# Two of four head groups normalised as features by queries, with row transfers in place of transposes

### What is the reference?

```python
q, k, v = heads(x @ wq), heads(x @ wk), heads(x @ wv)      # 16 heads of 16
q, k = rope(q), rope(k)
scores = einsum('hbqd,hbkd->hbqk', q, k) / sqrt(16)
attn = softmax(where(causal, scores, -inf), axis=-1)
o = einsum('hbqk,hbkd->hbqd', attn, v).transpose(1, 2, 0, 3).reshape(b, s, 256)
x = layernorm(x + o @ wo)
h = relu(s0 * (concatenate([x, -x]) @ sign(k0))) * 2       # 1024 features
h = relu(s1 * (h @ sign(k1))) * 2                          # 1024 features
x = layernorm(x + s2 * (h @ sign(k2)))
```

### Which lines change?

For groups 0 and 1 (DIRECT = 2, features 0 to 127) the transposes and the division by queries go. Instead SyncE spreads the four rows of sums over 128 partitions x 32 elements, VectorE inverts them (unit 4 of the next group), SyncE stores them to HBM and reads them back, each row to 32 partitions x 1024, VectorE multiplies o_t by them (unit 7), and four transfers pack the 64 rows of output into attn_t0. Groups 2 and 3 go as before; out_project turns one half of the features back instead of both. The multiplication writes to a buffer of the rotation (rope) of the next batch, which therefore waits for the packing. ScalarE's copy of the next group waits for the multiplication. The units in which the maxima are made stay as they were, but those of unit 4 are no longer held for normalise.

```diff
@@ -112,6 +112,10 @@
 OT_UNIT, SPLIT_UNIT = 3, 6
 
 
+DIRECT = 2
+RECIP_UNIT, TIMES_UNIT = 4, 7
+
+
 def shares(total, weights):
 
     sums = [sum(weights[:i]) for i in range(len(weights) + 1)]
...
@@ -204,12 +208,19 @@
         w0_diff = bits[:, 14 * F:18 * F].bitcast(F16).rearrange("p (c n) -> p c n", c=NC)
         k2_u8 = bits[:, 12 * F:14 * F].rearrange("p (c n) -> p c n", c=8)
         o_t = sb("o_t", [P, S], F32)
-        attn = sb("attn", [P, T, D], F32)
-        attn_t = region[:, 0:NC * S].rearrange("p (c n) -> p c n", c=NC)
+        attn = sb("attn", [P, T, P], F32)
+        attn_t0 = sb("attn_t0", [P, S], F32)
+        attn_t1 = region[:, 0:S]
+        attn_t = (attn_t0, attn_t1)
+
+
+        o_scaled, recip_rows = swapped, turned
+        sums = sb("sums", [P, S // 32], F32)
+        sums_inv = sb("sums_inv", [P, S // 32], F32)
 
 
         attn_flat = attn[:, :, :].rearrange("p t d -> p (t d)")
-        turn_bufs = ((swapped, turned, rest), (attn_flat[:, 0:S], attn_flat[:, S:2 * S], o_t[:, :]))
+        turn_bufs = ((swapped, turned, rest), (attn_flat, attn_t0[:, :], o_t[:, :]))
         x1_hi = sb("x1_hi", [P, NC, S], F16)
         x1_lo = sb("x1_lo", [P, NC, S], F16)
         y = sb("y", [P, 4, D], F32)
...
@@ -376,6 +388,29 @@
                 for r in range(3):
                     sp.dma_start(q_st[KR + r:KR + r + 1, STACK_OF[g], :, :].rearrange("p j (t n) -> p (j t) n", n=P),
                                  m_parts[:, r, :]).then_inc(m_rows, 16)
+
+            def load_sums(b, g):
+
+                sp.wait_ge(o_copied, b * 8 + 2 * g + 2)
+                sp.sem_inc(sp_passed, 1)
+                sp.dma_start(sums[:, :], o_t[HD:P:32, :].rearrange("p (c n) -> p c n", n=32)).then_inc(sums_in, 16)
+
+            def spread_inverses(b, g):
+
+                sp.wait_ge(recip_done, b * 4 + g + 1)
+                sp.sem_inc(sp_passed, 1)
+                sp.dma_start(sums_hbm[g].rearrange("j (c n) -> (j c) n", n=32), sums_inv[:, :]).then_inc(inv_stored, 16)
+                sp.wait_ge(inv_stored, (b * DIRECT + g + 1) * 16)
+                sp.sem_inc(sp_passed, 1)
+                sp.dma_start(recip_rows, sums_hbm[g].unsqueeze(1).to_broadcast([HG, 32, S])).then_inc(inv_in, 16)
+
+            def pack(b, g):
+
+                sp.wait_ge(normed, b * 4 + g + 1)
+                sp.sem_inc(sp_passed, 1)
+                for j in range(HG):
+                    sp.dma_start(attn_t0[HD * (HG * g + j):HD * (HG * g + j + 1), :],
+                                 o_scaled[32 * j:32 * j + HD, :]).then_inc(packed, 16)
 
             def load_x(b):
 
...
@@ -416,8 +451,14 @@
                 stack(b, 3)
                 if not last:
                     load_xt(b + 1, f)
+                load_sums(b, 0)
                 max_rows(b, 2)
+                spread_inverses(b, 0)
+                pack(b, 0)
+                load_sums(b, 1)
+                spread_inverses(b, 1)
                 max_rows(b, 3)
+                pack(b, 1)
                 if not last:
                     store_parts(b + 1, 0)
                     store_parts(b + 1, 1)
...
@@ -643,7 +684,7 @@
                 for g in range(G):
                     for u in range(NU):
                         n = (MX_AT if f is not None else MX_AT_FIRST)[NU * g + u]
-                        ot = u == OT_UNIT and g > 0
+                        ot = u == OT_UNIT and g > DIRECT
                         if g == G - 1 and u == 0 and not last:
 
                             project_qk(b + 1, 0, 0)
...
@@ -653,9 +694,7 @@
                             scores_t(b, f, g, u, 0)
 
 
-                        after_ot = u == OT_UNIT + 1 and 0 < g < G - 1
-                        places = 2 if after_ot else 4
-                        share = [0] * (4 - places) + [spread(n, i, places) for i in range(places)]
+                        share = [spread(n, i, 4) for i in range(4)]
                         take(steps, share[0])
                         if not early:
                             scores_t(b, f, g, u, 1)
...
@@ -673,8 +712,6 @@
                             if g == G - 1 and not last:
                                 pe.wait_ge(cos_done, (b + 1) * 4 + 1)
                             turn_o(b, g - 1)
-                        if after_ot:
-                            pe.wait_ge(normed, b * 4 + g)
                         take(steps, share[2])
                         take(product, 1)
                         take(steps, share[3])
...
@@ -703,10 +740,8 @@
 
                     if h == 1 and not last:
                         pe.wait_ge(v_copied, (b + 1) * 2 + 2)
-                    for c in range(NC):
-                        for t in range(4):
-                            mm = turn(psum[:, 2 - 2 * h + c, t * P:(t + 1) * P],
-                                      attn[:, 4 * h + t, c * P:(c + 1) * P])
+                    for t in range(4):
+                        mm = turn(psum[:, 2 - 2 * h, t * P:(t + 1) * P], attn[:, 4 * h + t, :])
                     mm.then_inc(at_mm, 1)
                 if not last:
                     pe.wait_ge(cos_done, (b + 1) * 4 + 2)
...
@@ -714,12 +749,13 @@
                     pe.wait_ge(wo_in, 16)
                 pe.wait_ge(mx_read, b * MXB + MXB)
                 pe.wait_ge(o_copied, b * 8 + 8)
+                pe.wait_ge(packed, (b + 1) * DIRECT * HG * 16)
                 for t in range(T):
                     if t % 4 == 0:
                         pe.wait_ge(at_copied, b * 2 + t // 4 + 1)
                     for c in range(NC):
                         mm = pe.matmul(psum[:, 4 + t // 2, (t % 2) * D:(t % 2 + 1) * D],
-                                       attn_t[:, c, t * P:(t + 1) * P], w_o[:, c, :],
+                                       attn_t[c][:, t * P:(t + 1) * P], w_o[:, c, :],
                                        start=(c == 0), stop=(c == NC - 1), skip_group_check=True)
                     mm.then_inc(wo_mm, 1)
 
...
@@ -808,8 +844,10 @@
             def copy_o(b, g, h):
 
                 act.wait_ge(pv_done, b * 36 + NU * g + (5 if h == 0 else NU))
-                if g > 0:
-                    act.wait_ge(ot_mm, b * 4 + g)
+                if 0 < g <= DIRECT:
+                    act.wait_ge(normed, b * 4 + g)
+                elif g > DIRECT:
+                    act.wait_ge(ot_mm, b * (G - DIRECT) + g - DIRECT)
                 act.activation(o_t[:, h * BANK:(h + 1) * BANK], psum[:, 6 + h, :], ACT.Copy).then_inc(o_copied, 1)
 
             def attention(b, last):
...
@@ -827,7 +865,7 @@
                     copy_v(b + 1, 1)
                 for h in range(2):
                     act.wait_ge(at_mm, b * 2 + h + 1)
-                    act.activation(attn_t[:, :, h * BANK:(h + 1) * BANK], psum[:, 2 - 2 * h:4 - 2 * h, :], ACT.Copy)\
+                    act.activation(attn_t1[:, h * BANK:(h + 1) * BANK], psum[:, 2 - 2 * h, :], ACT.Copy)\
                         .then_inc(at_copied, 1)
 
             def mlp_weights():
...
@@ -958,6 +996,9 @@
                 ps = psum[:, bank:bank + 2, :].rearrange("p b n -> p (b n)")
                 dve.wait_ge(qk_mm, b * 4 + n + 1)
                 dve.sem_inc(dve_passed, 1)
+                if n == 0 and not first(b):
+                    dve.wait_ge(packed, b * DIRECT * HG * 16)
+                    dve.sem_inc(dve_passed, 1)
                 dve.stream_shuffle(swapped, ps, SWAP).then_inc(swap_done, 1)
                 yield
                 if n or not first(b):
...
@@ -1152,17 +1193,33 @@
 
                 q = 4 if g < G - 1 else 2
                 o = psum[:, q:q + 2, :].rearrange("p b (t j d) -> p (b t) j d", t=4, j=HG)
-                dve.wait_ge(ot_mm, b * 4 + g + 1)
+                dve.wait_ge(ot_mm, b * (G - DIRECT) + g - DIRECT + 1)
                 if g or not first(b):
                     dve.wait_ge(normed, b * 4 + g)
                 dve.reciprocal(recip[:, :, :], o[:, :, :, HD]).then_inc(recip_done, 1)
                 dve.wait_ge(recip_done, b * 4 + g + 1)
-                if g == 0 and not first(b):
+                if g == DIRECT and not first(b):
                     dve.wait_ge(at_mm, b * 2)
-                dst = attn[:, :, HG * HD * g:HG * HD * (g + 1)].rearrange("p t (j d) -> p t j d", j=HG)
+                at = HG * HD * (g - DIRECT)
+                dst = attn[:, :, at:at + HG * HD].rearrange("p t (j d) -> p t j d", j=HG)
                 dve.tensor_tensor(dst, o[:, :, :, 0:HD],
                                   recip[:, :, :].unsqueeze(3).to_broadcast([P, T, HG, HD]), ALU.mult)\
                     .then_inc(normed, 1)
+
+            def invert_sums(b, g):
+
+                dve.wait_ge(sums_in, (b * DIRECT + g + 1) * 16)
+                if b + g:
+                    dve.wait_ge(inv_stored, (b * DIRECT + g) * 16)
+                dve.reciprocal(sums_inv[:, :], sums[:, :]).then_inc(recip_done, 1)
+
+            def times_inverses(b, g):
+
+                dve.wait_ge(inv_in, (b * DIRECT + g + 1) * 16)
```

(16 more changed lines are left out.)

### Where does the old version spend its time?

One profiled execution on the slowest core, in us unless ns is written; L12 is line 12 of the kernel. 1 busy time (PEld: TensorE's weight loads), 2 busy tenths in 40 slices (PEclk: granted clock), 3 DMA queues, 4 the chain that ended last, 5 costly groups with the idle time before them and its releaser, 6 DMA issues.

```text
span 1886.2 us, 45836 instructions
## 1 busy us (share of the span) xinstructions
PE 1797.6 (95%) x19137; PEld 953.8 (51%) x19137; DVE 1402.3 (74%) x4347; ACT 837.4 (44%) x984; POOL 358.4 (19%) x358
## 2 busy tenths in 40 slices
PE   6799999999999999999999999999999999999898
PEld 3344655445554545545455455454555445554454
DVE  6876698857988489865897759986698856988234
ACT  1556322763247522564315742277322763237521
POOL 5213020222112220112201212022120231112100
PEclk8699999999999999999999999999999999999999
DMA  8421440224302433205232063121540214401000
GB/s 234 99 60 34 126 101 13 70 51 118 92 24 59 102 90 79 62 11 139 56 76 70 3 157 76 38 70 24 136 101 13 70 40 119 101 13 48 2 1 23
DMA packets 63150, 132.06 MB, mean 70 GB/s; under 512 B 10912, under 2 KB 30112, under 8 KB 56992
## 3 DMA queue, kind: packets, MB, share of 16 engines
q1 hardware_dynamic: 62944, 129.13, 27.2%
HBM read 69.60 MB, written 57.15 MB: 67 GB/s over the span
## 4 chain that ended last, share of the span: by engine, by line
PE 71%; DVE 11%; issue 6%; ACT 5%; DMA 3%; POOL 2%; SPq 1%; POOLq 0%; DVEq 0%; ACTq 0%
PE psum L550 21%; PE psum L520 18%; PE psum L622 9%; PE psum L509 6%; PE psum L536 6%; ACT region L805 4%; PE psum L474 4%; DVE mx L1117 3%; PE psum L451 3%; PE psum L440 3%; DMA k_st<-scratch 2%; PE psum L721 2%; DVE mx L1113 2%; DVE dump L1121 1%; POOL rstd L900 1%
## 5 line engine op out<-in xcount | busy, mean ns | idle before, releaser
L805 ACT ACTIVATE region<-psum 128x1024 f32<-128x1024 f32 x576 | 557.2, 1026 | 268.8 <-PE psum L550 268.3
L1117 DVE TENSOR_REDUCE mx<-psum 128x1 f32<-128x512 f32 (+2 forms) x1120 | 574.4, 525 | 97.1 <-PE psum L550 90.0
L520 PE MATMUL psum<-region,w 128*128 128x512 f16 x2048 | 519.8, 378 | 0.0
L550 PE MATMUL psum<-k_st,q_st 96*32 96x512 bf16 (+7 forms) x3768 | 456.3, 333 | 34.8 <-DVE mx L1113 7.9
L798 ACT ACTIVATE region<-psum 128x512 f16<-128x512 f32 x256 | 152.9, 597 | 556.8 <-PE psum L520 444.7
L550 PE MATMUL psum<-q_st,k_st 99*32 99x512 bf16 (+4 forms) x5976 | 326.8, 328 | 22.6 <-ACT region L805 11.0
L622 PE MATMUL psum<-region,v_all 128*32 128x256 f32 (+3 forms) x4096 | 321.6, 409 | 4.3 <-issue 2.2
L909 POOL TENSOR_SCALAR_AFFINE_SELECT region<-region 128x512 f32<-128x512 f32 x256 | 170.2, 684 | 742.9 <-ACT region L805 741.9
L520 PEld LDWEIGHTS psum<-region,w 128*128 128x128 f16 x2048 | 195.1, 97 | 213.4
L550 PEld LDWEIGHTS psum<-k_st,q_st 96*32 96x32 bf16 (+1 forms) x3768 | 151.9, 96 | 268.3 <-DVE mx L1121 57.1
L1121 DVE CUSTOM_DVE_ANT_0 dump<-psum,tri_sb 128x128 bf16<-128x128 f32 x896 | 235.6, 281 | 0.0
(11 more groups left out here) (94 smaller groups left out, 1254.3 us busy)
## 6 DMA issues: line engine op xcount, KB each, us to landing
scratch<-parts SPq DMA_DIRECT2D x62, 384.0 KB, 4.4
q_st<-scratch SPq DMA_DIRECT2D x31, 768.0 KB, 7.2
k_st<-scratch SPq DMA_DIRECT2D x31, 768.0 KB, 8.4
scratch<-parts SPq DMA_DIRECT2D x62, 256.0 KB, 4.5
region<-in_xt SPq DMA_DIRECT2D x8, 1024.0 KB, 11.6
x_res<-in_x SPq DMA_DIRECT2D x8, 1024.0 KB, 9.7
out<-y SPq DMA_DIRECT2D x16, 512.0 KB, 2.9
scratch<-parts SPq DMA_DIRECT2D x62, 128.0 KB, 4.3
```

The source lines that it names most:

```text
L520: mm = pe.matmul(psum[:, q, :], w1[:, c, o * P:(o + 1) * P], a[:, c, :], start=(c == 0 and i == 0), stop=(c == 7 and i == 1), skip_group_c ...
L550: mm = pe.matmul(psum[i:i + columns[0], bank, col:col + n], weights[..., at + i:at + i + columns[0]], moving, start=start, stop=stop, skip ...
L805: act.activation(probs[:, U % RING, 2 * h:2 * h + 2, :], psum[:, 2 * h:2 * h + 2, :], ACT.Exp, scale=SCALE).then_inc(exp_done, 1)
L1117: op = dve.tensor_reduce(mx[:, g % 2, j, t, a // BANK:a // BANK + 1], psum[:, bank, col:col + wide], AX.X, ALU.max)
```

### How long did it take before?

| | before |
|---|---|
| time, median of 3 runs | 1884.86 us (1884.03 to 1886.75) |
| the profiled execution: its time, its span | 1887.88 us, 1886.2 us |
| TensorE (PE) busy, matmul | 1797.6 us (95%) |
| VectorE (DVE) busy | 1402.3 us (74%) |
| ScalarE (ACT) busy | 837.4 us (44%) |
| GpSimd (POOL) busy | 358.4 us (19%) |
| DMA queue of SyncE (q1) | 62,944 packets, 129.13 MB |

### Faster or slower?

Slower: a run takes 4.8% more time than it did.

The changed kernel takes 1974.05 us (median of 4 runs, 1972.04 to 1977.21) against 1884.44 us before, in the same comparison: ratio 1.0478, 95% interval 1.0457 to 1.0499. It is slower by about 90 us, some 11 us for each of the eight batches. The forecast was 1873 us.

What follows compares the result with a forecast made beforehand. TensorE was taken to bound the kernel. Per batch, 2.6 us for transposes and 0.3 us for VectorE's idle time, less about 1 us: net 1.9 us, 15 us in eight; first batch plus 3 us. Expected 1873 us, range 1861 to 1889.

Steps and rivals of the forecast that it cites:

- That TensorE bounds the kernel and that taking transposes off it pays: TensorE, busy 95% of the span, loses 24 transposes a batch, worth 2.6 us a batch on the chain.
- the length of the broadcast: Inverses read back from HBM: 3.3 to 5 us after a store of about 2 us; VectorE waits 0 to 2 us.
- The first batch: Group 2's row maxima are split just ahead of the multiplication, so all transfers are waited for once: plus 3 us.
- no wait in the other turn: In group 2's turn the multiplication falls into a gap ahead of the split of the maxima and should cost nothing.
- The order on SyncE: Store and broadcast come after the row transfers of the maxima, 1.8 us, within about 7 us between units 4 and 7.
- The slower outcome that the prediction named: Both round trips take 4 us longer, VectorE and TensorE stall, 3 us a batch net, about 1900 us; slower 0.16.

### Why was the prediction wrong?

**The main cause.** The kernel takes 1974.05 us against 1884.44 because the inverses of the sums arrive too late for VectorE. They are spread by one transfer whose source has only 4 rows outermost. It kept 0.25 of the 16 DMA engines busy and took 7.4 to 9.4 us from issue to use, behind a store that held it back by 1.5 to 3.8 us. VectorE stood 82.5 us before the 16 multiplications, and TensorE, whose maxima VectorE did not fetch meanwhile, stood behind it. With the whole inversion's transfers left out (and with them the division of the two groups) the kernel took 1863.55 us, so they cost 110 us. Of these, 72 are the shape of the broadcast: with the same bytes in four transfers, one for each row with 32 copies outermost, the DMA share was 0.86 to 0.95 and the kernel took 1901.95 us. Another 26 us went when, besides, the store was issued ahead of the row transfers of the maxima (1876.10 us). The last 13 us are in part what is still waited for (6.8 us), and the rest is open.

The Trainium skill, "DMA: Bandwidth & Descriptors", section "Rules for kernel authors", states that "an outermost dim of size c < 16" confines a DMA "to at most c engines", and that the number is set by the slowest dimension of both sides. The trace agrees: 4 rows outermost on the source against 128 partitions on the other side, and a share of 0.25.

**Where TensorE's time went.** The change and the kernel without the inversion's transfers issue the same 18945 matmuls. The span of the first is 112.6 us longer (1973.4 less 1860.8). Of that, 78.8 us are idle time of TensorE (170.1 against 91.3 us, span less busy), and 33.8 us are matmuls that take longer (1803.3 against 1769.5 us busy). The second part goes with the clock: the mean granted clock is 0.959 in the first kernel and 0.983 in the second. After TensorE had done nothing from about 856 to 864 us the granted clock was 0.50, the lower of its two levels (1.2 GHz), over 862 to 870 us, and eight projections after the next standstill, with the clock at 0.50 as they began, took 6.19 us where the kernel before took 3.63. The trace shows the fall to 0.50 at 14 of the 16 places where TensorE stood for the multiplication, so most of the standstills were paid for again in the matmuls behind them.

**That TensorE bounds the kernel and that taking transposes off it pays: right.** The prediction put the gain at 2.6 us a batch for the transposes and 0.3 us for VectorE's shorter idle time, and took about 1 us off for the multiplication and a short wait. With all transfers left out the gain was 21 us, 2.7 us a batch. So the multiplication of 1.2 us can have cost little, though no run leaves it out.

**The step that failed: the length of the broadcast.** The prediction said that storing takes about 2 us and the broadcast 3.3 to 5 us, so that VectorE waits 0 to 2 us before group 0's multiplication and not at all before group 1's. The store was sized nearly right (1.7 us from its issue to the broadcast's in the median, 3.8 at most). The broadcast was mis-sized: it took 7.4 to 9.4 us, 7.6 in the median of 16. The price came from a row for a store of 512 KB, 3.3 us, a transfer with 128 partitions outermost; the source here has 4 rows outermost. With half the bytes in the same 4-row shape a broadcast took 4.6 to 5.1 us and the kernel 1911.74 us. The first batch, where the prediction allowed 3 us more, waited 10.9 us.

**The second half of the same step: no wait in the other turn.** The gap in VectorE's work ahead of the split of the maxima was expected to hide group 1's multiplication. In the batch read it began at 886.4 us, but the inverses were there at 890.8: 4.4 us of waiting, and the split stands behind the multiplication. The slack was not the 7 us assumed either: from the reciprocal to the point where VectorE was ready for the multiplication it was 8.4 us in group 0's turn and 5.7 us in group 1's (9.6 and 6.6 in the first batch). Group 1's eight waits make 33.0 of the 82.5 us.

**The order on SyncE was seen and priced too low.** The prediction counted the row transfers of the maxima ahead of the store at 1.8 us. On the chain the store was issued about 3.5 us after the reciprocal had begun (849.83 less 846.38 us): the three transfers take 1.8 us to issue, and they first wait for VectorE's split of the maxima. In the kernel with four short broadcasts, issuing the store ahead of those rows took the wait from 27.0 to 6.8 us and the time from 1901.95 to 1876.10 us, just under the kernel before.

**The slower outcome that the prediction named had the right mechanism and too small a size.** It said that the round trips may take 4 us longer, that VectorE then stalls and TensorE with it, and that the kernel takes about 1900 us. It left out the clock, and the row that it gave as a reason was a store, not the broadcast. A wait of 5.2 us in the mean, 16 times, with the clock's part behind it, gave 1974. It should have had more than a chance of 0.16, since the sum put transfers of 7.1 to 8.8 us into about 7 us of slack.

**What was not the cause.** The next rotation waits 46.4 us in sum for the packing. But with the inversion's transfers left out, the kernel with the packing, and 46.0 us of that wait, takes 1863.55 us, and the one without the packing 1863.49. The load of the transfers is not the main cause either: with the multiplication one unit later, and the same transfers, VectorE waited 46.3 us instead of 82.5 and the kernel took 1934.61 us.

### What carries over to other kernels?

Before a transfer is priced by its bytes, look at the outermost dimension of both of its sides: a source of four rows, spread to 128 partitions in one transfer, ran on a quarter of the DMA engines. Where an engine runs in program order, a wait placed ahead of work that feeds the bounding engine can cost its full length, and again in the clock behind it (82.5 us of waiting went with 110 us here). Give such a chain of transfers the sum of its parts as slack, with what stands ahead of it in the issuing queue, or move the wait: one unit, about 2.6 us, was worth 39 us here. A long wait that holds up nothing else, such as the 46 us for the packing, cost nothing.

### What did the runs show of the hardware that I had not expected?

- A broadcast of 512 KB in one transfer with 4 rows outermost took 7.4 to 9.4 us from issue to use, at a DMA share of 0.25 and 70 to 106 GB/s while it ran, with four of its 128 packets under way at once; four transfers of 128 KB with 32 copies outermost reached 238 to 258 GB/s, and took 4.0 to 5.2 us from the first issue to VectorE's start, 1.72 us of it issuing.
- Standing still made the work behind it slower: 33.8 us more of busy time for the same 18945 matmuls, at a mean granted clock of 0.959 instead of 0.983.
